# The last segment sum of a graph network: float32 rows stored as three bfloat16 terms and summed by one 16-bit matmul a tile

### Which function is being tuned?

```
h = relu(layernorm(x));  x = x + L0(h)     # mean over edges by dst
h = relu(layernorm(x));  x = x + L1(h)     # relations, two bases
h = relu(layernorm(x));  x = x + L2(h)     # attention over edges
h = relu(layernorm(x))
x = x + segment_sum(h[dst], src, 6250)     # the last sum
return x                                   # float32 (6250, 128)
```

### What does the change do?

The rows of the last sum are stored as three bfloat16 terms that add up to the float32 value: the value rounded to 16 bits, the rest rounded, and the rest of that. ScalarE rounds, GpSimd subtracts. A row is now 768 bytes instead of 512. The one-hot is bfloat16, each tile has one matmul of 384 columns into a PSUM bank of its own (six in turn), and the accumulator has 384 columns a block. `final_phase` adds the terms' sums and x in seven parts and stores each part as it is done. The semaphores of the earlier sort are handed over and cleared in another phase. The diff, cut to its core:

```diff
-def sum_phase(nc, tag, acc, cols, place, blk, sorted_edges, table):
-    H, AHEAD, SUMS = G // 2, 2, 3
+def sum_phase(nc, tag, acc, place, blk, sorted_edges, table):
+    H, AHEAD, SUMS, cols = G // 2, 2, 6, TERMS * D
-        rows = [sb(f"rows{b}", [P, H, cols]) for b in range(RING)]
-        onehot = [sb(f"onehot{b}", [P, H, P]) for b in range(RING)]
-        sums = [own.enter_context(nc.psum_tensor(f"{tag}_sums{b}", [P, H, GAP], F32)) for b in range(SUMS)]
+        rows = [sb(f"rows{b}", [P, H, TERMS * D], BF16) for b in range(RING)]
+        onehot = [sb(f"onehot{b}", [P, H, P], BF16) for b in range(RING)]
+        sums = [own.enter_context(nc.psum_tensor(f"{tag}_sums{b}", [P, 512], F32)) for b in range(SUMS)]
...
-                        pool.indirect_dma_start(rows[b][:, j, 0:D], None, table,
+                        pool.indirect_dma_start(rows[b][:, j, :], None, table,
...
-                        nc.vector.tensor_tensor(a, a, sums[q % SUMS][:, j:j + 1, 0:cols], ALU.add).then_inc(added, 1)
+                        nc.vector.tensor_tensor(a, a, sums[(q * H + j) % SUMS][:, 0:cols].unsqueeze(1), ALU.add).then_inc(added, 1)
...
-                        if j % 2 == 0 and q >= SUMS:
-                            pe.wait_ge(added, (q - SUMS) * H + j + 2)
-                        done = nc.tensor.matmul(sums[q % SUMS][:, j, 0:cols], onehot[b][:, j, :], rows[b][:, j, :],
+                        if q * H + j >= SUMS:
+                            pe.wait_ge(added, q * H + j - SUMS + 1)
+                        done = nc.tensor.matmul(sums[(q * H + j) % SUMS][:, 0:cols], onehot[b][:, j, :], rows[b][:, j, :],
...
-def beta_phase(nc, acc, skip, zs, x, h, tmp, moments, stat, eps, wz, h_tab):
+def beta_phase(nc, acc, skip, zs, x, h, tmp, moments, stat, eps, wz, terms_tab):
...
+                rows = terms_tab.rearrange("(r b p) c -> r p b c", b=LB, p=P)
+                for r in range(R):
+                    sp.wait_ge(terms_ready, r + 1)
+                    sp.dma_start(rows[r], terms[r % 2][:].rearrange("p b t d -> p b (t d)")).then_inc(terms_stored, 16)
+                sp.wait_ge(terms_stored, 16 * R)
...
+                def rest(r, k, out, ready):
+                    nc.gpsimd.tensor_tensor(out, h[:, part_of(r), :], terms[r % 2][:, :, k, :], ALU.subtract).then_inc(ready, 1)
+
+                def rests(r):
+                    pool.wait_ge(first_ready, r + 1)
+                    rest(r, 0, h[:, part_of(r), :], rest_ready)
+                    pool.wait_ge(second_ready, r + 1)
+                    rest(r, 1, terms[r % 2][:, :, 2, :], terms_ready)
                 for r in range(R):
                     pool.wait_ge(att_ready, r + 1)
                     nc.gpsimd.tensor_tensor(skip[:, part_of(r), :], att[:, part_of(r), :], skip[:, part_of(r), :], ALU.subtract).then_inc(apart_ready, 1)
+                    if r >= 4:
+                        rests(r - 4)
+                for r in range(R - 4, R):
+                    rests(r)
...
+                def first(r):
+                    norm_relu(nc, act, h, tmp, r, centred, h_ready)
+                    act.wait_ge(h_ready, r + 1)
+                    if r >= 2:
+                        act.wait_ge(terms_stored, 16 * (r - 1))
+                    nc.scalar.activation(terms[r % 2][:, :, 0, :], h[:, part_of(r), :], ACT.Copy).then_inc(first_ready, 1)
+
+                def second(r):
+                    act.wait_ge(rest_ready, r + 1)
+                    nc.scalar.activation(terms[r % 2][:, :, 1, :], h[:, part_of(r), :], ACT.Copy).then_inc(second_ready, 1)
                 for r in range(R):
                     gate(r)
                     if r >= 2:
                         norm_root(nc, act, stat, eps, r - 2, var_ready, root_ready)
                     if r >= 3:
-                        norm_relu(nc, act, h, tmp, r - 3, centred, h_ready)
+                        first(r - 3)
+                    if r >= 4:
+                        second(r - 4)
                 for r in range(R - 2, R):
                     norm_root(nc, act, stat, eps, r, var_ready, root_ready)
-                    norm_relu(nc, act, h, tmp, r - 1, centred, h_ready)
-                norm_relu(nc, act, h, tmp, R - 1, centred, h_ready)
+                    first(r - 1)
+                    second(r - 2)
+                first(R - 1)
+                second(R - 2)
+                second(R - 1)
...
 def final_phase(nc, acc, x, out):
...
-                nc.vector.tensor_tensor(x[:], x[:], acc, ALU.add).then_inc(done, 1)
+                ch = Chain(dve, steps)
+                for r in range(R):
+                    here = part_of(r)
+                    term = lambda k: acc[:, here, k * D:(k + 1) * D]
+                    ch.link(nc.vector.tensor_tensor(term(1), term(1), term(2), ALU.add))
+                    ch.link(nc.vector.tensor_tensor(term(0), term(0), term(1), ALU.add))
+                    nc.vector.tensor_tensor(x[:, here, :], x[:, here, :], term(0), ALU.add).then_inc(done, 1)
```

More of the change, by code:

```diff
@@ L45 @@
 CODE = 512
+TERMS = 3
 T16 = 16
@@ L148, in build @@
     kv_tab = nc.dram_tensor("kv_tab", (NB * P, 2 * D), F32).ap()
+    terms_tab = nc.dram_tensor("terms_tab", (NB * P, TERMS * D), BF16).ap()
     dealt_dst = nc.dram_tensor("dealt_dst", (TRASH * K + TILES * P, WD), BF16).ap()
@@ L153, in build @@
     with ExitStack() as keep:
+        first_done = keep.enter_context(nc.semaphore("first_done"))
+        sent_dst, sent_src = ([keep.enter_context(nc.semaphore(f"sent_{name}{r}")) for r in range(RING)] for name in ("dst", "src"))
         def sb(name, shape, dt=F32, where=keep):
@@ L188, in build @@
                 done_with = rank_phase(nc, x_in, src_in, dst_in, et_in, x, h, tmp, moments, stat, ident, place, minus, before, lane, blk_dst, blk_src,
-                                       ends_src, eps, trash, ranks_dst, ranks_src, words_dst, words_src, h_tab, by_dst, by_src)
-                deal_phase(nc, ranks_dst, words_dst, place, trash, dealt_dst, done_with)
+                                       ends_src, eps, trash, ranks_dst, ranks_src, words_dst, words_src, h_tab, by_dst, by_src, first_done)
+                done_with = deal_phase(nc, ranks_dst, words_dst, place, trash, dealt_dst, sent_dst, done_with)
             with ExitStack() as sums0:
@@ L193, in build @@
                 w_raw, bias0 = sb("w_raw", [P, 2, D], F32, sums0), sb("bias0", [P, D], F32, sums0)
-                sum_deal_phase(nc, acc, place, blk_dst, by_dst, h_tab, ranks_src, words_src, ea_in, tmp, trash, dealt_src,
+                sum_deal_phase(nc, acc, place, blk_dst, by_dst, h_tab, ranks_src, words_src, ea_in, tmp, trash, dealt_src, sent_src, done_with,
                                x, bias0, w_raw, wl_in, bl_in, wr_in)
@@ L198, in build @@
             acc = sb("acc1", [P, NB, 2 * D], F32, sums1)
-            acc3 = acc[:].rearrange("p b c -> p (b c)")[:, 0:NB * D].rearrange("p (b c) -> p b c", c=D)
             of = Weights(nc, sums1)
@@ L213, in build @@
                 attend_phase(nc, acc, att, qtab, h, rep, x, skip, ident, place, blk_src, by_src, kv_tab)
-                beta_phase(nc, att, skip, zs, x, h, qtab[:, :, 0:D], moments, stat, eps, of.wz[:], h_tab)
-            sum_phase(nc, "l3", acc3, D, minus, blk_src, by_src, h_tab)
-            final_phase(nc, acc3, x, out)
+                beta_phase(nc, att, skip, zs, x, h, qtab[:, :, 0:D], moments, stat, eps, of.wz[:], terms_tab)
+        with ExitStack() as sums3:
+            acc = sb("acc3", [P, NB, TERMS * D], F32, sums3)
+            sum_phase(nc, "l3", acc, minus, blk_src, by_src, terms_tab)
+            final_phase(nc, acc, x, out)
 def rank_phase(nc, x_in, src_in, dst_in, et_in, x, h, tmp, moments, stat, ident, place, minus, before, lane,
-               blk_dst, blk_src, ends_src, eps, trash, ranks_dst, ranks_src, words_dst, words_src, h_tab, by_dst, by_src):
+               blk_dst, blk_src, ends_src, eps, trash, ranks_dst, ranks_src, words_dst, words_src, h_tab, by_dst, by_src, first_done):
     with ExitStack() as own:
@@ L257, in rank_phase @@
         zeros16 = sb("zeros16", [P, CQ], BF16)
-        first_idx, first_row, first_done = sb("first_idx", [P, 1], I32), sb("first_row", [P, D]), sem("first_done")
+        first_idx, first_row = sb("first_idx", [P, 1], I32), sb("first_row", [P, D])
         banks = [own.enter_context(nc.psum_tensor(f"sort_ps{s}", [P, 4, 512], F32)) for s in range(2)]
@@ L566, in one_hots @@
                     one_hot(nc, onehot[q % RING][:], iota[:], words[k % 3][:].bitcast(F32)[:, at:at + H, 2:3], H).then_inc(oh_ready, 1)
-                if cols > D:
-                    for b in range(RING):
-                        nc.vector.memset(rows[b][:, :, D:cols], 1.0)
                 nc.vector.memset(acc[:], 0.0).then_inc(cleared, 1)
@@ L606, with __init__ @@
 class Dealer:
-    def __init__(self, nc, own, tag, ranks, carried, dt, span, place, trash, table, room=None):
```

(43 more changed lines are left out.)

### Where does the old version spend its time?

How to read it: one execution, slowest core, us unless ns; L and a number is a source line. 1 busy time by engine, 2 the same in 40 slices (tenths; PEclk the granted TensorE clock), 3 DMA queues, 4 the chain that set the end, 5 groups by cost and what they waited for, 6 DMA issues and landing times. The chain is left out here.

```text
span 10342.4 us, 113441 instructions
## 1 busy us (share of the span) xinstructions
PE 6198.2 (60%) x29708; PEld 4617.5 (45%) x29708; DVE 6560.8 (63%) x14935; ACT 2732.4 (26%) x8897; POOL 7067.5 (68%) x7382
## 2 busy tenths in 40 slices
PE   8844577777777745666665656666666434444443
PEld 2223355555555544444444445555555333333333
DVE  7799877777777746666666656666666733333333
ACT  0033211111111114444444425555555400000000
POOL 0056677777777737777777667777777577777776
PEclk6555688888888867777777679999999855555555
DMA  2000132332323233333333334444444422222223
GB/s 89 0 22 11 34 74 72 74 72 72 74 72 74 70 46 56 55 55 55 55 55 55 45 89 111 112 112 111 112 112 111 79 55 54 54 54 54 54 54 59
DMA packets 1356996, 691.00 MB, mean 67 GB/s; under 512 B 1166676, under 2 KB 1207352, under 8 KB 1355592
## 3 DMA queue, kind: packets, MB, share of 16 engines
q0 software_dynamic: 267936, 604.23, 22.4%
q1 hardware_dynamic: 1088424, 79.52, 7.9%
HBM read 579.32 MB, written 103.90 MB: 66 GB/s over the span
## 5 line engine op out<-in xcount | busy, mean ns | idle before, releaser
L1614 POOL DMA_INDIRECT l_kv<-kv_tab,l_words x1616 | 1573.2, 974 | 503.8 <-issue 457.6
L858 POOL DMA_INDIRECT l_rows<-h_tab,l_index x1616 | 1539.8, 953 | 506.7 <-issue 445.3
L554 POOL DMA_INDIRECT l_rows<-h_tab,l_words x1616 | 1524.7, 944 | 516.0 <-issue 413.9
L1210 POOL DMA_INDIRECT l_rows<-h_tab,l_index x1616 | 1530.1, 947 | 507.5 <-issue 462.0
L600 PE MATMUL l_sums<-l_rows,l_onehot 128*128 128x128 f32 x3232 | 826.6, 437 | 1294.8 <-issue 1102.2
L1345 PE MATMUL l_sums<-l_weighted,l_rows 128*128 128x256 f32 x3232 | 1187.8, 532 | 646.2 <-issue 533.6
L600 PEld LDWEIGHTS l_sums<-l_rows,l_onehot 128*128 128x128 f32 x3232 | 719.3, 327 | 1402.0 <-issue 1280.7
L588 DVE TENSOR_TENSOR acc<-acc,l_sums 128x128 f32 x1616 | 464.2, 287 | 1324.1 <-PE l_sums L600 1118.7
L1224 ACT ACTIVATE l_weighted<-l_onehot,l_weights 128x128 f32<-128x128 bf16 x3232 | 987.5, 388 | 1057.1 <-DVE l_onehot L505 1000.5
L1345 PEld LDWEIGHTS l_sums<-l_weighted,l_rows 128*128 128x128 f32 x3232 | 819.0, 265 | 816.7 <-issue 560.2
L719 PE MATMUL src_sums<-tmp 128*128 128x288 f32 x3128 | 1081.3, 500 | 61.9 <-DVE tmp L694 61.8
(11 more groups left out here) (316 smaller groups left out, 10929.5 us busy)
## 6 DMA issues: line engine op xcount, KB each, us to landing
l_rows<-h_tab,l_index POOLq DMA_INDIRECT x3232
l_kv<-kv_tab,l_words POOLq DMA_INDIRECT x1616
l_rows<-h_tab,l_words POOLq DMA_INDIRECT x1616, 2.5
l_words<-dealt_src SPq DMA_DIRECT2D x404, 38.0 KB
dealt_src<-h SPq DMA_DIRECT2D x4, 3136.0 KB, 25.1
l_attr<-in_edge_attr SPq DMA_DIRECT2D x44, 272.0 KB, 4.5
h_tab<-h SPq DMA_DIRECT2D x21, 448.0 KB, 3.0
kv_tab<-acc SPq DMA_DIRECT2D x7, 896.0 KB, 4.0
```

The lines of the kernel that those rows point to most:

```text
L554: pool.indirect_dma_start(rows[b][:, j, 0:D], None, table, bass.IndirectOffsetOnAxis(ap=words[k % 3][:, at + j, 0:1], axis=0)).then_inc(ro ...
L858: pool.indirect_dma_start(rows[b][:, j, 0:D], None, table, bass.IndirectOffsetOnAxis(ap=index[q // Q16 % WORDS][:, q % Q16 * H + j, :], ax ...
L1210: pool.indirect_dma_start(rows[b][:, j, :], None, h_tab, bass.IndirectOffsetOnAxis(ap=index[q // Q16 % WORDS][:, q % Q16 * H + j, :], axis ...
L1614: pool.indirect_dma_start(kv[s][:, e, :], None, kv_tab, bass.IndirectOffsetOnAxis(ap=words[s][:, e, 0:1], axis=0)).then_inc(kv_ready[b], 16)
```

### How fast was the old version?

| what | value |
|---|---|
| time, median of 3 (lowest to highest) | 10355.83 us (10352.82 to 10356.34) |
| the profiled execution: its own time, its span | 10344.12 us, 10342.4 us |
| last gather of attention's stage to first gather of the last sum | about 8170 to 8286.21 us |
| stretch 9000 to 9500 us: busy PE, DVE, POOL | 204.61, 175.56, 377.84 us |
| the same stretch: gathers (POOL), granted TensorE clock, DMA share | 401, 0.50, 0.26 |
| stretch 10280 to 10300 us: DMA share, GB/s | 0.91, 40 |
| stretch 8160 to 8180 us (end of attention's gathers): DMA share, GB/s | 0.96, 82 |

### Did it help?

The kernel needs nearly the same time, 0.35% more.

The changed kernel takes 10391.24 us (median of 8 runs, 10390.29 to 10392.87) against 10355.88 us (10352.82 to 10358.04, 8 runs): 35.4 us slower, a ratio of 1.0035 with a 95% interval of 1.0024 to 1.0046. The profiled execution took 10379.08 us over a span of 10377.3 us; 10377.3 less 10342.4 is 34.9 us, so the two profiled executions show the same difference.

A forecast was written before the change was run, and what follows sets the result against it. GpSimd's gathers were taken to bind the last sum, 1.25 us a tile for 1,616 tiles, unchanged. Costs at the two ends summed as 18 + 10 + 1 = 29 us, giving 10,385 us, range 10,371 to 10,403 us.

The forecast's parts named there:

- 18 us at the end of the attention layer: Attention layer's last phase: five parts left after the last old subtraction, plus a store, end near 8301 us, before 8282.4.
- nothing in the last sum: Last sum: GpSimd's gathers bind it at 5.0 us a quad, VectorE needs 4.1, so its 2,015 us stay.
- 10 us at the output: Kernel's end: three additions of seven parts take 23.5 us for 6.7, the exposed store about 2.5 for 9.
- 1 us for the last additions: The last additions, counted apart from the three additions of seven parts at the output, add 1 us.
- 0 to 15 ns more a gather: Last sum's gathers: the wider rows' bytes cost 0 to 15 ns each; the dearest case, 15 ns, adds 24 us.
- off the path: Last sum: what the change takes from TensorE saves no time, since GpSimd's gathers bind.
- The accumulator's clearing hides: Start of the last sum: clearing grows from 5.3 to 16 us, but gathers run up to 20 us ahead, costing nothing.
- a backlog of five parts at 7.2 us: Attention layer's end: five parts remain after 8262.4 us, about 7.2 us each, 36 us in all, to 8298.4 us.
- The way to the other side: Attention layer's end: 2 us subtractions let five parts end with the last relu, about 8287 us; 10,373 us, within 0.2% (0.22).

The follow-up runs named there:

- the four experiments on one chip: The changed kernel without GpSimd's subtractions (10370.16 us), with float32 operands (10389.64), with memsets instead (10373.84), and without subtractions plus one last addition a part (10356.7).

### Why the forecast of about 29 us slower was right, and which of its terms were mis-sized

The forecast was 10,385 us, 29 us over the kernel before, as 18 us at the end of the attention layer, nothing in the last sum, 10 us at the output and 1 us for the last additions. Measured: 10,391 us, 35.4 us slower. In the traces these terms are 26.2, 3.1, 6.7 and 1.0 us, less 2.1 us by which the phase began earlier. The places were right; that the sum came within 7 us owes something to luck, since one term was 8 us too small and another 3 us too large.

**The main cause.** The split of h into three terms was put where nothing covers it, between the attention layer and the last sum. That phase grew from 82.2 to 108.4 us: 11.8 us because VectorE was shut out while GpSimd subtracted, and 14.4 us of serial tail. The new end, with three additions a part and a store behind each part, costs 6.7 us more. With the subtractions left out, the kernel was 22.0 us slower than before instead of 35.4; with two of the three last additions left out as well, 8.6 us. The end was then 5.4 us shorter than in the kernel before; what that offsets is 9.9 us of tail, which ScalarE's copies and the stores make without GpSimd, and about 5 us in and behind the last sum.

**The last sum gains nothing and loses little: right, with a small cost put at nothing.** It is bound by GpSimd, which makes descriptors at one gather per 1.25 us. Before, 1,616 gathers of 512 bytes a row took a median of 944 ns of it each; after, 946 ns at 768 bytes; the attention's, at 1,024 bytes, had a median of 946 too. The forecast had allowed 0 to 15 ns more a gather and added none. The 2 ns make GpSimd busy for 3.1 us more, and from the start of the first gather to that of the last it was 2,016.0 us before and 2,018.8 after. TensorE's work fell from 204.6 to 143.8 us in 500, and VectorE's rose from 175.6 to 281.3; neither was waited for in the long run. The saving in matmuls was off the path, as forecast.

**The accumulator's clearing hides: right.** It went from 5.3 to 15.7 us, and TensorE's first product came 16.7 us after the first gather instead of 6.4, with GpSimd gathering on at 1.25 us all the while. No gather waited.

**18 us at the end of the attention layer: the term that was too small, and wrong in its parts.** It measured 26.2 us. The forecast took GpSimd's old subtraction, 2.97 us, as the price of a new one, and let a backlog of five parts at 7.2 us set the end, with VectorE undisturbed. The last old subtraction ended 67.3 us into the phase instead of 62.2, because VectorE had been held up: 5.1 us that the forecast did not have. From there the five parts took 37.2 us against 36 forecast, but that agreement is luck: their ten subtractions are 18.8 us of work, and GpSimd waited for the rest. The new subtractions took 1.88 us. The 2.97 was not work alone: the operation began 0.05 us behind a multiplication of VectorE of 1.09 us and ended 1.9 us after it. GpSimd and a VectorE operation with two operands in SBUF ran one after the other, whichever came first; when GpSimd was first, VectorE's addition of seven numbers took 1.85 us instead of 0.17. Over the phase three groups of such operations grew by 3.8, 4.6 and 3.3 us, 11.7 in all, and the same three were back at their old size once the subtractions were gone. With float32 in place of 16-bit operands VectorE was held up just as much (2.07 us a subtraction, a stretch of 90.7 us against 89.6), so the type is not the reason. With GpSimd writing the same places and reading nothing, operations with two operands were free again (0.17 us inside a memset of 0.84) and the stretch fell to 80.6 us.

The Trainium skill has this in SBUF — State Buffer, section "Who interferes with whom": a VectorE instruction with two SBUF inputs contends with a GpSimd instruction that reads SBUF, not with one that only writes it, and the port pair they share is an exclusive lock. This case's traces agree (1.85 us beside a subtraction, 0.17 beside a memset). By the same section `tensor_scalar` can enter a two-port mode if its operands allow it, and in such a mode VectorE contends with GpSimd. Here one of seven numbers took 0.86 us beside a memset of 0.84; that it ran in that mode is not shown.

**The tail.** Behind VectorE's last operation, 4.4 us had been enough for a relu and a store. Now each part goes from ScalarE to GpSimd twice, the last two do so after VectorE is through, and the last store follows: 18.8 us. ScalarE's wait of 4.7 us for a free buffer is a small part of it: with three buffers in place of two the tail was 16.2 us. Without GpSimd's subtractions it was 14.3 us, since ScalarE's copies, a wait for a buffer and the store stayed.

**10 us at the output: right in kind, too large.** VectorE's 23.5 us were right (22.9 measured), but the old phase had been priced at 15.7 us, additions and 9 us of storing, where it lasted 20.9 from its addition to the end, since 14.2 us followed the addition; the new one lasts 27.6, with 4.7 us behind the last addition where 2.5 had been forecast. The difference is 6.7 us. With one addition a part in place of three the phase took 15.5 us, less than before, so storing in parts hides part of the store (8.4 us stay behind the last addition instead of 14.2), and the two further additions a part cost 12 us.

**The way to the other side** was that the subtractions take 2 us instead of 3 and the phase then ends with the last relu. The first half came true and the second did not: the waiting went over to VectorE, and the tail was not a backlog of GpSimd but a chain of copies, subtractions and stores that ended 17.2 us after the last relu.

**What stays open.** The 3.1 us that GpSimd was busy longer with the gathers came in all runs with the wide rows (3.0 to 3.7 us); whether the width makes them or where the rows now lie was not tried. Behind the last gather it was 1.0 us more than before in the changed kernel and 2.4 to 2.7 in the four experiments on one chip, where the kernel before has no trace; that was not taken apart. Nor was the tail, beyond the wait for a buffer and the subtractions.

### What carries over to other kernels?

A matmul made cheaper is worth nothing where the stage's rhythm is set by the making of gather descriptors; look first for the engine whose count of operations fills the stage, here 1.25 us by 1,616. Work that prepares data for such a stage must go inside a covered stretch, since at a phase's end every hand-over counts in full; here such a place was not tried. And before a duration of GpSimd or VectorE is used as a price, look in the timeline at what the other one ran at its start: the bar may hold a wait for the other engine, and the operation that is added may make the other engine wait in turn, as it did here while both read SBUF.

### What did the runs show of the hardware?

- Making the descriptors of a gather of 128 rows took GpSimd nearly the same time at 512, 768 and 1,024 bytes a row: medians of 944, 946 and 946 ns.
- GpSimd's subtraction of 896 numbers a partition: 1.88 us with one 16-bit operand, 2.07 us with two of float32. A bar of 2.98 us for it, with two of float32, held about 1 us of waiting (0.9 us by the 2.07, 1.04 us by the end of VectorE's multiplication).
- An operation on seven numbers a partition, 0.17 us alone, lasted as long as the GpSimd operation that it met: 1.85 us beside a subtraction, 0.86 us (a tensor_scalar) beside a memset.
- At the end of both sums a quad took about 6.7 us in place of 5.0, with the DMA engines busy for 0.91 to 0.93 of the time whether 512 bytes (40 GB/s) or 768 bytes a row (59 GB/s) were moved; at 1,024 bytes it was 0.96 at 82 GB/s. So in these stretches the time went by the row and not by the byte. Why those last rows are slow was not tried.
